# The reciprocal root of seven LayerNorms as a power on POOL

**Profile.** The page is one execution under the profiler, slowest core; times in us unless marked ns, Lnnn a source line. Parts: engine busy times, 40 slices in busy tenths (PEclk is TensorE's granted clock), DMA queues, the critical chain, the costliest instruction groups (busy, mean ns, idle before and its releaser), DMA issues. The chain is left out here.

```text
span 448.7 us, 6847 instructions; the slowest of 8 cores (436.6 to 448.7 us)
## 1 busy us (share of the span) xinstructions
PE 348.7 (78%) x2446; PEld 225.3 (50%) x2446; DVE 207.8 (46%) x707; ACT 132.4 (29%) x295; POOL 78.1 (17%) x99
## 2 busy tenths in 40 slices
PE   6599998788466896775787566779967875767897
PEld 2477774666134563432243344568832442334585
DVE  4926767736858525495733155302157333214000
ACT  3246554463012042101241231212123421123451
POOL 1402211100003000001004000084402003100592
PEclk9869999955568899698898998969999998879899
DMA  7970000000000004980000000693045000000200
GB/s 177 278 247 3 2 1 2 0 1 0 1 1 0 1 3 100 270 287 1 0 1 0 1 1 4 111 206 61 0 166 210 2 0 1 1 0 1 95 0 12
DMA packets 11505, 25.26 MB, mean 56 GB/s; under 512 B 968, under 2 KB 8400, under 8 KB 10192
## 3 DMA queue, kind: packets, MB, share of 16 engines
q1 hardware_dynamic: 11472, 24.83, 20.2%
HBM read 24.63 MB, written 0.20 MB: 55 GB/s over the span
## 5 line engine op out<-in xcount | busy, mean ns | idle before, releaser
L142 PE MATMUL psum<-zeros_bf 128*128 128x512 bf16 x152 | 47.7, 465 | 15.4 <-PEq L252 4.8
L1590 PE MATMUL psum<-L_ffn_hT,experts_L_ffn 128*128 128x256 f32 x192 | 49.5, 403 | 4.8 <-DVE L_ffn_hidden L1665 4.4
L1590 PEld LDWEIGHTS psum<-L_ffn_hT,experts_L_ffn 128*128 128x128 f32 x192 | 37.9, 201 | 12.2 <-issue 6.2
L1578 PE MATMUL psum<-L_ffn_hidden,experts_L_ffn 128*128 128x256 f32 x128 | 33.0, 398 | 7.3 <-POOL L_ffn_hidden L1535 5.4
L142 PEld LDWEIGHTS psum<-zeros_bf 128*128 128x128 bf16 x152 | 16.3, 113 | 41.5 <-issue 32.3
L1578 PEld LDWEIGHTS psum<-L_ffn_hidden,experts_L_ffn 128*128 128x128 f32 x128 | 25.5, 200 | 11.9 <-POOL L_ffn_hidden L1535 5.8
L130 DVE TENSOR_TENSOR x<-x,psum 128x512 f32<-128x512 f32 (+1 forms) x8 | 4.4, 552 | 53.1 <-PE psum L1613 40.8
L1665 DVE TENSOR_TENSOR L_ffn_hidden<-L_ffn_gate,psum 128x512 f32<-128x512 f32 x17 | 11.7, 687 | 36.0 <-ACT L_ffn_gate L1627 35.9
L1535 POOL TENSOR_TENSOR L_ffn_hidden<-L_ffn_hidden,L_ffn_spread 128x512 f32<-128x512 f32 x16 | 20.0, 1266 | 37.8 <-DMA L_ffn_spread<-scratch 27.5
L1019 DVE TENSOR_REDUCE L_attn_nmax<-psum 128x16 f32<-128x2048 f32 x9 | 20.4, 2287 | 7.2 <-PE psum L798 4.5
L1627 ACT ACTIVATE L_ffn_gate<-psum 128x512 f32<-128x512 f32 x17 | 10.2, 598 | 40.9 <-PE psum L1590 40.9
(11 more groups left out here) (443 smaller groups left out, 647.8 us busy)
## 6 DMA issues: line engine op xcount, KB each, us to landing
experts_L_ffn<-in_L_ffn_experts SPq DMA_DIRECT2D x4, 1536.0 KB, 16.6
L_ffn_spread<-scratch SPq DMA_DIRECT2D x8, 512.0 KB, 13.5
experts_L_ffn<-in_L_ffn_experts SPq DMA_DIRECT2D x4, 1024.0 KB, 11.3
w_L_attn<-in_L_attn SPq DMA_DIRECT2D x1, 1360.5 KB, 10.5
x<-in_x SPq DMA_DIRECT2D x4, 256.0 KB, 6.7
experts_L_ffn<-in_L_ffn_experts SPq DMA_DIRECT2D x4, 256.0 KB, 5.4
L_ffn_spread<-scratch SPq DMA_DIRECT2D x1, 1024.0 KB, 5.1
w_L_xattn<-in_L_xattn SPq DMA_DIRECT2D x1, 833.0 KB, 17.0
```

What stands on the lines that cost most here:

```text
L142: pe.matmul(net.psum[:, bank, :], net.zeros_bf[:, 0:P], net.zeros_bf[:], start=True, stop=True)
L1578: last = pe.matmul(y_ps, piece(n, j, parts - 1), hidden[:, n % RING, j, :], start=not started, stop=(n == steps - 1 and j == PAIR - 1))
L1590: last = pe.matmul(up_ps(n, i)[:, j * S:(j + 1) * S], piece(n, j, i), hT[:], start=True, stop=True)
```

**Timings so far.**

| what | value |
|---|---|
| median of three runs | 462.67 us (450.34 to 466.47) |
| the profiled execution: time, span of its slowest core | 450.34 us, 448.7 us |
| spans of the eight cores | 436.6 to 448.7 us |
| busy: TensorE products, DVE, ACT, POOL | 78%, 46%, 29%, 17% |

**Computes.**

```python
def _layernorm(x, axis=-1, eps=1e-05):
    m = jnp.mean(x, axis=axis, keepdims=True)
    v = jnp.var(x, axis=axis, keepdims=True)
    return (x - m) / jnp.sqrt(v + eps)
...
def _rms_norm(x, w):                       # inside the attention of layer 3
    rms = jnp.sqrt(EPS + jnp.mean(x * x, axis=-1, keepdims=True))
    return x / rms * w
```

**Modification.** In the three self-attentions of layers 1 to 3, the three feed-forward parts of layers 1 to 3 and the inner feed-forward of layer 3's attention, DVE only aggregates the moments; POOL adds epsilon and raises to the power -0.5, with a constant tile of -0.5 made in the prologue, and DVE then waits for POOL. In layer 3's attention the root is taken of twice as many columns, and in the inner feed-forward (the root-mean-square variant) POOL also makes the square of the mean and its sum with the variance. POOL's instructions for the root stand first in the block, ahead of the memsets of the routers. The first part, the quantised linear map and the cross-attentions keep the old way.

```diff
+def norm_moments(dve, net, sem):
+    for t in range(T):
+        dve.bn_aggr(net.moments[:, t, :], net.stats[:, t, :]).then_inc(sem, 1)
+
+def norm_powers(pool, net, sem, twofold=False):
+    v, var = net.norm_a, net.var[:, 0:T]
+    n, steps = (2 * T, TWOFOLD_STEPS) if twofold else (T, POWER_STEPS)
+    pool.wait_ge(sem, T)
+    pool.tensor_scalar(v[:, 0:T], var, 1.0, LN_EPS, ALU.mult, ALU.add).then_inc(sem, 1)
+    if twofold:
+        pool.tensor_scalar(v[:, T:2 * T], var, 1.0 + LN_EPS, LN_EPS * LN_EPS, ALU.mult, ALU.add).then_inc(sem, 1)
+    pool.wait_ge(sem, steps - 1)
+    pool.tensor_tensor(net.rstd[:, 0:n], v[:, 0:n], net.minus_half[:, 0:n], ALU.pow).then_inc(sem, 1)
...
             @block.gpsimd
             def _(pool):
+                norm_powers(pool, net, norm_step)
                 router.constants(pool)
...
                 dve.wait_ge(net.loaded[name], 16)
-                norm_scales(dve, net, norm_step)
-                dve.wait_ge(norm_step, NORM_STEPS)
+                norm_moments(dve, net, norm_step)
+                dve.wait_ge(norm_step, POWER_STEPS)
                 dve.wait_ge(router.set_up, 2)
                 normalise(dve, net, 0, h, h_ready)
...
+    def powers(self, pool, sem):
+        own = Steps(pool, sem, 0, self.STEPS)
+        own.n = T
         own.settle()
-        own.done(dve.tensor_tensor(a, mean, mean, ALU.mult))
+        own.done(pool.tensor_tensor(a, mean, mean, ALU.mult))
         own.settle()
-        own.done(dve.tensor_tensor(a, a, net.var[:, 0:T], ALU.add))
+        own.done(pool.tensor_tensor(a, a, net.var[:, 0:T], ALU.add))
         own.settle()
-        own.done(dve.tensor_scalar(a, a, 1.0, LN_EPS, ALU.mult, ALU.add))
+        own.done(pool.tensor_scalar(a, a, 1.0, LN_EPS, ALU.mult, ALU.add))
         own.settle()
-        inverse_root(own, a, net.root2[:, 0:T], b)
-        own.close()
+        own.done(pool.tensor_tensor(net.root2[:, 0:T], a, net.minus_half[:, 0:T], ALU.pow))
```

More of the change, by code:

```diff
@@ L115, in norm_scales @@
     assert own.n == norm_steps(tiles)
+POWER_STEPS, TWOFOLD_STEPS = T + 2, T + 3
+def norm_moments(dve, net, sem):
[10 more added lines that the diff above has]
+    pool.tensor_tensor(net.rstd[:, 0:n], v[:, 0:n], net.minus_half[:, 0:n], ALU.pow).then_inc(sem, 1)
 def normalise(dve, net, b, h, ready, tiles=T):
@@ L157, in make_constants @@
     pool.memset(net.v1[:], 0.0).then_inc(made, 1)
-    pool.wait_ge(made, 8)
+    pool.memset(net.minus_half[:], -0.5).then_inc(made, 1)
+    pool.wait_ge(made, 9)
     pool.memset(net.v1[:, :, :, D8:D8 + 1], 1.0).then_inc(made, 1)
@@ L772, in _ @@
             def _(pool):
+                norm_powers(pool, net, norm_step, twofold=pair_rope)
                 if latent:
@@ L976, in _ @@
                 if pair_rope:
-                    twofold_scales(dve, net, norm_step)
+                    norm_moments(dve, net, norm_step)
                     dve.wait_ge(norm_step, TWOFOLD_STEPS)
                 else:
-                    norm_scales(dve, net, norm_step)
-                    dve.wait_ge(norm_step, NORM_STEPS)
+                    norm_moments(dve, net, norm_step)
+                    dve.wait_ge(norm_step, POWER_STEPS)
                 rstd = net.rstd[:, T:2 * T] if pair_rope else net.rstd[:, 0:T]
@@ L1527, in _ @@
             def _(pool):
+                if rows:
+                    rows.powers(pool, norm_step)
+                else:
+                    norm_powers(pool, net, norm_step)
                 if E:
@@ L2153, in __init__ @@
         self.net, self.w = net, net.weights["L3_attn_ffn"]
-    STEPS = T + 3 + ROOT_STEPS
+    STEPS = T + 4
     def scales(self, dve, sem):
         net = self.net
-        own = Steps(dve, sem, 0, self.STEPS)
-        a, b, mean = net.norm_a[:, 0:T], net.norm_b[:, 0:T], net.mean[:, 0:T]
         for t in range(T):
-            own.done(dve.bn_aggr(net.moments[:, t, :], net.stats[:, t, :]))
+            dve.bn_aggr(net.moments[:, t, :], net.stats[:, t, :]).then_inc(sem, 1)
+    def powers(self, pool, sem):
+        net = self.net
+        a, mean = net.norm_a[:, 0:T], net.mean[:, 0:T]
+        own = Steps(pool, sem, 0, self.STEPS)
+        own.n = T
         own.settle()
-        own.done(dve.tensor_tensor(a, mean, mean, ALU.mult))
+        own.done(pool.tensor_tensor(a, mean, mean, ALU.mult))
         own.settle()
-        own.done(dve.tensor_tensor(a, a, net.var[:, 0:T], ALU.add))
+        own.done(pool.tensor_tensor(a, a, net.var[:, 0:T], ALU.add))
         own.settle()
-        own.done(dve.tensor_scalar(a, a, 1.0, LN_EPS, ALU.mult, ALU.add))
+        own.done(pool.tensor_scalar(a, a, 1.0, LN_EPS, ALU.mult, ALU.add))
         own.settle()
-        inverse_root(own, a, net.root2[:, 0:T], b)
-        own.close()
+        own.done(pool.tensor_tensor(net.root2[:, 0:T], a, net.minus_half[:, 0:T], ALU.pow))
     def rows(self, dve, b, h, ready):
@@ L2210, in prologue @@
     net.zeros_bf = keep("zeros_bf", [P, 4 * P], BF16)
+    net.minus_half = keep("minus_half", [P, 2 * T], F32)
     net.v1 = keep("v1", [P, T, H16, 32], F32)
```

**After the run.** The kernel now needs 3.4% more time.

The kernel after takes 469.33 us (median of 12 runs, 462.10 to 491.89) against 462.67 for the kernel before (13 runs, 448.40 to 486.31). Their ratio is 1.0341, 95% interval 1.0264 to 1.0419: the change makes the kernel slower by about 15 us.

What follows compares the result with a forecast made beforehand. It took the serial chain from moments to normalisation at each layer's start as the bound, with POOL late from clearing semaphores; the delays summed to about +5 us (1.1%), giving 467.5 us, range 453 to 476.

Steps and rivals of the forecast that it cites:

- What bounds the place, and what takes its place: At a layer's serial start: nine DVE instructions of about 0.16 us leave the path; POOL, clearing semaphores first, starts 2.38 us late.
- The price of the power: POOL's power in the root: 0.2 to 0.3 us, estimated from a small POOL instruction of 193 ns.
- POOL's wait on itself: Between POOL's scaling and its power in the root: counted as 0.2 us.
- the signal to DVE: From POOL's finished power to DVE's normalisation: counted as about 0.15 us.
- the step from POOL's first instruction to the normalisation: At a layer's start: scaling, POOL's wait, power and signal together, some 0.85 us.
- The rival of a slow power of 1.5 us: Nearly every start grows 1.2 us more, ending about 475 us; slower by over 2% was given 0.26.
- The delays: Later normalisation at the starts: +1.1 us in rows 1, +1.3 in the last layer, about +1.5 in the root-mean-square variant.
- The other four: The remaining starts, those behind fewer semaphores or longer warming hiding most: 0 to 0.7 us each, 1.3 together.
- the sum of the delays: Over all the changed starts: the later normalisations add to about +5 us, 1.1%, taken as the kernel's growth.
- hardly a change: Whole kernel: 467.5 us, leaning to slower; within 2% was given a chance of 0.70.

**Why the prediction was right about the late start and wrong in its size.**

**What bounds the place, and what takes its place: right.** The prediction held that the chain from the moments to the normalisation is on the path, and that POOL, which clears the semaphores of the part before ahead of its own work, can't begin the power before some 2.4 us have gone. The trace of the kernel after has POOL's first instruction 2.41 and 2.43 us behind DVE's in the feed-forwards of layers 2 and 3, behind 34 clears that are 71 ns apart. This late start is the main cause of the 3.4%: with the clears moved behind the root on POOL, and nothing else changed, the kernel took 454.77 us against 457.32 before the change, and its median core (the median of the cores' spans) 440.1 us against 442.9 before and 453.1 after the change; with the clears given to SyncE the median core took 442.1. And with the Newton steps kept on DVE, but the normalisation made to wait for POOL's unused power, the kernel took 470.09 against 457.32, and its median core 455.4. The late start alone makes the loss; where the root is computed doesn't.

**The price of the power: too low, of little weight.** It was put at 0.2 to 0.3 us, after a small POOL instruction of 193 ns; it measured 0.70 us. POOL's wait on itself (0.2 us) and the signal to DVE (0.15) were put too high; they had no row behind them and measured 0.09 and 0.03. So the step from POOL's first instruction to the normalisation, forecast as 0.85 us, measured 1.01. The rival of a slow power of 1.5 us did not come about either. The Trainium skill, in "GPSIMD Engine Reference", section 3.1, gives an instruction on POOL two software dispatch hops where VectorE has one; the 191 ns of a small scaling on POOL against 161 for a small step on DVE agree with that.

**The delays: right.** 1.1, 1.3 and 1.5 us were forecast for the feed-forwards of layers 2 and 3 and the root-mean-square variant; 1.28, 1.30 and 1.24 were measured. The other four came to 2.2 us instead of 1.3. All seven: 6.0 instead of about 5.

**The step that failed: the sum of the delays was taken for the growth of the time, and TensorE's clock was put at nothing.** "About +5 us, 1.1%" became 467.5 us and "hardly a change"; measured were +3.4%, some 15 us. (That 469.33 lies near 467.5 is luck: the 5 us were added to a median of 462.67, while the executions that are compared went from 449.9 to 465.2. The range of 453 to 476 was drawn round the scatter of the runs.) Before the change a core spent 99.0 us of its span at 1.2 GHz, after it 121.7, and the median core grew by 10.2 us, not by 6.0. The attention of layer 3 shows it best. Its normalisation starts 1.2 us later, but it takes 32.9 us instead of 30.1. A thin stretch of TensorE's work, with few products between waits, kernel before and kernel after, core 0:

```profile
332.41 0.40 PE L804 MATMUL psum<-ident_bf,mparts 128*128 128x128 bf16 x4 [1.26 <-DVE mparts L1032]
333.57 1.14 PE L813 MATMUL psum<-L_attn_qz,L_attn_kT 32*128 32x512 f32 x8 [0.77 <-ACT L_attn_mz L960]
334.50 0.42 PE L821 MATMUL psum<-L_attn_mz,ones_bf 32*128 32x512 bf16 x4
```

```profile
342.83 0.40 PE L827 MATMUL psum<-ident_bf,mparts 128*128 128x128 bf16 x4 [1.26 <-DVE mparts L1055]
344.00 1.79 PE L836 MATMUL psum<-L_attn_qz,L_attn_kT 32*128 32x512 f32 x8 [0.77 <-ACT L_attn_mz L983]
345.48 0.73 PE L844 MATMUL psum<-L_attn_mz,ones_bf 32*128 32x512 bf16 x4
```

The work and the idle times (1.26 and 0.77 us) are the same to the hundredth. Before, the clock is 2.4 GHz throughout; after, the clock records hold a stretch at 1.2 GHz that begins at 344.4 us, within the eight products, which take 1.79 us instead of 1.14. Two windows of the kernel after, up to that time and from it on (third figure from the end: granted clock):

```profile
342.80:344.30 1.50, 0.70 (x8) 0.56 (x12) 1.50 (x1) 1.02 (x2) 0.00 (x0) 1.00 0.00 0
344.30:347.90 3.60, 3.27 (x16) 0.69 (x10) 1.45 (x5) 2.53 (x3) 0.00 (x0) 0.53 0.00 0
```

The records of the kernel before have such a stretch in this part on one core of eight, those of the kernel after on all eight. Taken over all the runs, the clock fell in this stretch on all 28 counted cores of the kernels whose normalisation came late in this part, and on 3 of the 22 of those where it didn't. With this one part made late by 1.44 us and all others left as they were, the part took 33.2 to 36.4 us: on seven of eight cores the longer idle time before the transposes had itself brought the clock down too. Filling that idle time with six more products on zeros left the part at 32.9 us, so here it is the later start more than the gap that brings the clock down. That what counts is where the thin stretch comes to lie in time is argued from this, not shown. The Trainium skill, in "TensorE: Matmul & The Clock Gate", section "What's actually happening", says that the gate that sets the clock looks at TensorE's activity in a window that runs on freely and is not reset when a kernel starts; the same idle times at the two clocks agree with that, and no run here tests it further.

**What stays open.** The 4.2 us by which the median core grew beyond the delays were traced in part, to the clock in the attention of layer 3 (2.8 us longer for a delay of 1.2) and in that of layer 2 (33.8 us instead of 32.3 for a delay of 0.16, with 13.7 us at 1.2 GHz instead of 6.8); in the other parts what the clock cost wasn't isolated. The step from the median core (10.2 us) to the slowest one (448.7 to 462.8 us in the two profiled executions) is a wider scatter of the cores, and it goes with the clock: in the kernel after the shortest core, 444.6 us, spent 92.2 us at 1.2 GHz and the longest, 462.8 us, 144.0. Why the cores differ stays open.

**What to carry to other kernels.**

Before work is moved to an engine that looks idle, look at when that engine can start, not at how busy it is: a late memset with "issue" as its releaser can be the sign that its queue holds work the profile doesn't count, and housekeeping can be put behind the work that others wait for. Where a trace shows TensorE's clock going up and down between its two levels, don't take the sum of the delays for the growth of the time: 6 us of delays cost the median core 10 us here, and with the root first in POOL's queue the same change cost nothing (454.77 us against 457.32, the median core 440.1 against 442.9).

**What the runs showed of the hardware.**

Clearing semaphores on POOL costs time that no busy row shows: the records of the clears stand 71 ns apart (58 on SyncE), and at the starts of the parts POOL's first instruction came 1.01 us behind DVE's after 13 clears and 2.41 us after 34. Put behind the power, 34 clears began as the power started and ended 2.4 us later. A power of 128 x 2 elements on POOL takes 0.70 us and one of 128 x 4 takes 1.01 us, against 0.19 us for a scaling of 128 x 2. The same eight products with the same idle time before them took 1.14 us at 2.4 GHz and 1.79 us where the clock fell to 1.2 GHz among them.
